# Scores from stacked bfloat16 parts, a ring of four PSUM banks, and new orders of work

## The chip, the cores and the metric

The kernel runs on one core of a Trainium2 chip. The metric is the device time of one execution in microseconds (us), median over several runs. The engines are named as in the profile: PE (TensorE matmuls), PEld (its weight loads), DVE (VectorE), ACT (ScalarE), POOL (GpSimd), SP (SyncE, which here only issues transfers).

## What is computed

Eight sequences of 256 rows by 128 columns, float32, go through three layers: a feed-forward (FFN) layer (IN), attention, and the same FFN layer again (OUT).

```python
x = x + 0.5 * ffn(_layernorm(x))
x = x + attn(_layernorm(x))
x = x + 0.5 * ffn(_layernorm(x))

# attn: 16 heads, 16 features, head width 64, chunks of 128 rows; per head
phi(x) = [1, x / f**0.25, (x outer x) / (sqrt(2) * sqrt(f))]       # f = 16
attn = (phi(q) @ phi(k).T) * mask                                # causal
y = (attn @ v + phi(q) @ S) / (attn.sum(-1) + phi(q) @ z)        # S, z: sums over earlier chunks
# ffn: 9 paths of 32 hidden values, one path chosen per row
x_mixed = mix[0] * x[-1] + mix[1] * x[0] + mix[2] * x[+1]
scores = tanh(x_mixed @ Wo1 + bo1) @ Wo2 + bo2; idx = argmax(scores)
y = layernorm(x + (x_mixed @ W1[idx] + b1[idx]) @ W2[idx] + b2[idx]) * gamma + beta
```

## The kernel before

With two chunks the attention is done directly: the product of the feature maps of a query and a key is 1 + s/4 + s²/32 for s = q·k, which is ((1 + s/4)² + 1)/2. So per head the kernel makes the scores s, squares them with scale and bias, adds one, masks, and multiplies with the values. The factor cancels against the denominator.

Work is cut by sequence n (8), by group g of four heads (4 per sequence), and for the FFN by half j (128 rows). Each engine has an order of its own, written out by hand as a `front`, a `step(k)` run for k = 0 to 7, and a `tail`; `only(task, n)` runs a task if 0 <= n < 8. In a step, tasks of different sequences are interleaved: attention of sequence k-1, the IN layer of k+2 to k+4, the OUT layer of k-4 and k-3. Engines run strictly in these orders and meet at semaphores.

PSUM has eight banks: `S` (four, the scores of one group, one head each), `Dn` (one, the denominator) and the ring `G` (three). Each PE task that ends in the ring calls `fill`, which takes the next bank in turn and waits until its last user has been read out; the reader calls `take`.

PE tasks, by the line under which the profile shows them: `transpose_in` L252, `gate_hidden` L261, `gate_scores` L269, `path_hidden` L275, `transpose_hidden` L282, `path_out` L293, `path_biases` L300, `transpose_seq` L308, `project` L317 (q, k), `project_v` L326, `scores` L339, `values` L356, `sums` L370 (the denominators), `spread_den` L380, `project_out` L392. All are float32 but `spread_den` (bfloat16). A float32 matmul of the program is two MATMUL and two LDWEIGHTS rows in the profile.

Most of them use the whole 128 x 128 array ("full"). Three are narrow in columns, 128 rows by 32 columns, four side by side: `gate_hidden`, `values` and `sums`. `scores` is narrow in rows, four tiles of 32 x 128, one for each head of the group (16 features, the other 16 rows of the tile zeroed in k by `take_k`). `gate_scores` uses 64 rows. In the order before, the shape of the array changes 204 times from one task to the next: 108 times between full and narrow in columns, 47 between full and `scores`, 17 between narrow in columns and `scores`, 25 between full and `gate_scores`, 7 between narrow in columns and `gate_scores`.

Around the scores: ACT copies q and k from the ring to SBUF (`take_q` L691, `take_k` L778 and L779, the two masked copies of k), PE makes 8 float32 matmuls for a group into `S`, ACT squares them in two halves (`square` L742), adds one (`one_more` L751), DVE masks (`mask_scores` L973), POOL adds the two key chunks (`sum_keys` L625), and PE multiplies (`values`, `sums`). DVE also inverts the denominators (`invert_den` L979), multiplies (`divide` L985) and adds the residual (`add_attention` L990); then the OUT layer may start. For one FFN layer of one sequence DVE does the statistics, `side_taps` (L897, L899), `choose_path` (L906 to L914), two `mask_hidden` (L926), `add_paths` (L934 and statistics), `centre_out` (L946) and `scale_out` (L957).

```python
for key in range(NT):
    for r in range(GROUP):
        rows = slice(HALF * r, HALF * (r + 1))
        mm = pe.matmul(S[:, r, P * (1 - key):P * (3 - 2 * key)], k_[rows, P * key:P * (key + 1)],
                       q_[rows, P * key:L], start=True, stop=True)
```

Of the kernel before, what the change touches and what calls it, by code (L numbers as in the profile page):

```python
# [11 lines left out]
P = 128  # L12
NSEQ, L, D = 8, 256, 128
NT = L // P
# [9 lines left out]
NRING = 3  # L24
# [5 lines left out]
FIRST_COLS = {"mix": 3, "pair": 2, "bo1": 1, "bo2": PATHS, "wo2": NT * PATHS, "wo1": DM, "w1": HID}  # L30
# [15 lines left out]
def macaron(nc, x_d, first_d, second_d, qk_d, v_d, o_d, out_d):  # L46
    with ExitStack() as ctx:
# [23 lines left out]
        gamma_half = sb("gamma_half", [P, D])  # L71
        beta_half = sb("beta_half", [P, D])
# [3 lines left out]
        x_att = sb("x_att", [P, NSEQ, NT, D])  # L76
        x_out = sb("x_out", [P, NSEQ, NT, D])
# [6 lines left out]
        moments = per_layer("moments", 3, [P, NT, 2])  # L84
        rstd = per_layer("rstd", 3, [P, NT])
        shift = per_layer("shift", 3, [P, NT])
# [12 lines left out]
        zn = per_layer("zn", 2, [P, NT, D])  # L99
# [9 lines left out]
        qs = [sb(f"qs{i}", [P, 2, L]) for i in range(2)]  # L109
        ks = [sb(f"ks{i}", [P, 2, 2, L]) for i in range(2)]  # L110
# [5 lines left out]
        rden = sb("rden", [P, L])  # L116
        rden_high = sb("rden_high", [P, 2, L], BF16)
        rden_rest = sb("rden_rest", [P, L])
# [3 lines left out]
        S = ps("S", [P, GROUP, 512])  # L122
# [14 lines left out]
        eps_ready = sem("eps_ready")  # L137
        cut_ready = sem("cut_ready")
# [17 lines left out]
        s_filled = sem("s_filled")  # L156
        squared = sem("s_squared")
# [13 lines left out]
        pair = first[:, FIRST_AT["pair"]]  # L171
# [5 lines left out]
        gamma = second[:, SECOND_AT["gamma"]]  # L177
        beta = second[:, SECOND_AT["beta"]]
# [66 lines left out]
        def _(pe):  # L245
# [897 lines left out]
```

## Time and profile before

| | |
|---|---|
| time, median of 3 runs | 279.19 us (277.78 to 279.79) |
| time of the profiled execution | 277.97 us |
| its span, first to last instruction | 276.2 us |
| PE busy, instructions | 251.2 us (91%), 2710 |
| DVE busy | 177.2 us (64%) |
| ACT busy | 164.8 us (60%) |
| POOL busy | 133.2 us (48%) |
| mean granted TensorE clock | 0.991 |

Busy time is the union of an engine's instructions; a matmul's end is modelled, so start-to-start times are the safer reading for PE. The profiled execution's time lies 1.8 us above its span.

### The profile page before, as it was taken

Reading aid. Unit: us, or ns where it says so; the run is one execution under the profiler, and the core shown is the slowest. Engines: PE = TensorE matmul, PEld = TensorE weight load, DVE = VectorE, ACT = ScalarE, POOL = GpSimd, SP = SyncE. Lnnn points to the kernel's source line nnn. Section 1 sums busy time; section 2 is a strip of 40 time slices with the busy share of each in tenths; the row PEclk is TensorE's granted clock in tenths of the full one; section 3 lists DMA queues with packets and bytes.
Section 4 is the critical chain, followed back from the end, with each engine's and each line's share of the span. In section 5 each row is a group of like instructions: output and inputs, shape, how many; then the busy total and the mean of one; then the engine's idle time right before and its main releaser. Section 6 shows DMA issues by size and latency. Waiting matters only on the chain.

```text
span 276.2 us, 6944 instructions
## 1 busy us (share of the span) xinstructions
PE 251.2 (91%) x2710; PEld 171.6 (62%) x2710; DVE 177.2 (64%) x465; ACT 164.8 (60%) x314; POOL 133.2 (48%) x247
## 2 busy tenths in 40 slices
PE   0598879999999999999999999999999998999782
PEld 0266644756676577566766678667666854867671
DVE  2359656774767386567777559666664764787574
ACT  2333759777864985486628764878387647542310
POOL 4612677359245944173345455456374339451412
PEclk9999999999999999999999999999999999999978
DMA  7600000000000000000000000000000000000001
GB/s 240 216 0 1 4 1 0 2 2 2 0 4 2 0 2 2 0 2 1 2 21 1 4 2 19 2 2 0 21 2 1 2 21 0 4 2 0 21 19 38
DMA packets 5023, 4.63 MB, mean 17 GB/s; under 512 B 256, under 2 KB 4480, under 8 KB 4992
## 3 DMA queue, kind: packets, MB, share of 16 engines
q1 hardware_dynamic: 4416, 2.62, 3.2%
q10 hardware_dynamic: 576, 1.57, 1.5%
q8 instruction: 22, 0.36, 0.5%
q14 instruction: 9, 0.07, 0.1%
HBM read 3.14 MB, written 1.05 MB: 15 GB/s over the span
## 4 chain that ended last, share of the span: by engine, by line
PE 75%; POOL 9%; DVE 9%; issue 3%; ACT 2%; DMA 1%; POOLq 0%; DVEq 0%
PE G L356 15%; PE G L392 11%; PE G L326 9%; PE S L339 8%; PE G L293 6%; PE Dn L370 6%; PE G L275 5%; PE G L317 5%; PE G L282 4%; PE G L380 2%; POOL shift L568 2%; POOL rstd L563 2%; PE G L269 1%; PE G L252 1%; PE G L261 1%
## 5 line engine op out<-in xcount | busy, mean ns | idle before, releaser
L625 POOL TENSOR_TENSOR A<-A 128x512 f32<-128x512 f32 x32 | 41.1, 1287 | 72.2 <-ACT A L751 52.7
L742 ACT ACTIVATE A<-S 128x768 f32<-128x768 f32 x64 | 48.1, 806 | 5.3 <-PE S L339 5.3
L356 PE MATMUL G<-A,V 128*32 128x256 f32 (+1 forms) x1024 | 48.6, 328 | 0.1
L973 DVE SCALAR_TENSOR_TENSOR A<-A,causal 128x1024 f32<-128x1024 f32 x32 | 39.8, 1243 | 7.9 <-ACT A L742 7.6
L356 PEld LDWEIGHTS G<-A,V 128*32 128x32 f32 x1024 | 30.1, 110 | 22.4 <-issue 9.5
L985 DVE TENSOR_TENSOR yT<-num,G 128x1024 f32<-128x1024 f32 x16 | 19.5, 1220 | 29.1 <-PE G L380 29.1
L691 ACT ACTIVATE num<-G 128x512 f32<-128x512 f32 x32 | 19.1, 595 | 31.4 <-PE G L356 31.4
L326 PE MATMUL G<-wvT,xaT 128*128 128x512 f32 x64 | 34.0, 614 | 0.0
L392 PE MATMUL G<-woT,yT 128*128 128x128 f32 x256 | 30.6, 278 | 0.0
L339 PE MATMUL S<-qs,ks 32*128 32x128 f32 (+1 forms) x512 | 29.9, 347 | 0.6 <-ACT A L742 0.6
L392 PEld LDWEIGHTS G<-woT,yT 128*128 128x128 f32 x256 | 29.2, 192 | 0.8
L339 PEld LDWEIGHTS S<-qs,ks 32*128 32x128 f32 x512 | 23.1, 184 | 10.2 <-issue 5.7
L293 PE MATMUL G<-second,hT 99*128 99x128 f32 x192 | 26.2, 288 | 0.3 <-DVE hm L926 0.3
L293 PEld LDWEIGHTS G<-second,hT 99*128 99x128 f32 x192 | 24.4, 199 | 2.1 <-DVE hm L926 0.8
L691 ACT ACTIVATE hT<-G 99x384 f32<-99x384 f32 x32 | 15.4, 487 | 16.6 <-PE G L282 16.5
L275 PE MATMUL G<-first,xm 128*128 128x288 f32 x64 | 24.0, 459 | 0.7 <-DVE score L906 0.5
L691 ACT ACTIVATE V<-G 128x512 f32<-128x512 f32 x32 | 19.1, 597 | 6.4 <-PE G L326 6.3
L370 PE MATMUL Dn<-A,head_row 128*32 128x256 f32 x256 | 21.1, 389 | 0.6 <-POOL A L625 0.6
L926 DVE TENSOR_TENSOR hm<-G,hm 128x288 f32<-128x288 f32 x32 | 13.8, 438 | 9.6 <-PE G L275 9.3
L751 ACT ACTIVATE A<-A 128x512 f32<-128x512 f32 x32 | 20.0, 624 | 0.0
L727 ACT ACTIVATE th<-G,first 64x128 f32<-64x128 f32 x16 | 5.8, 362 | 22.8 <-PE G L261 22.8
L282 PE MATMUL G<-ident,hm 128*99 128x128 f32 x96 | 17.3, 293 | 0.9 <-DVE hm L926 0.9
(84 smaller groups left out, 375.6 us busy)
## 6 DMA issues: line engine op xcount, KB each, us to landing
out_dram<-x_out SPq DMA_DIRECT2D x8, 128.0 KB, 1.8
x_in<-in_x_dram SPq DMA_DIRECT2D x1, 640.0 KB, 9.3
second<-in_second_dram ACTq DMA_DIRECT2D x1, 589.5 KB, 4.7
woT<-in_wo_dram SPq DMA_DIRECT2D x1, 512.0 KB, 9.9
wvT<-in_wv_dram ACTq DMA_DIRECT2D x1, 512.0 KB, 8.6
x_in<-in_x_dram SPq DMA_DIRECT2D x1, 256.0 KB, 4.9
wqk<-in_wqk_dram ACTq DMA_DIRECT2D x1, 256.0 KB, 7.5
first<-in_first_dram ACTq DMA_DIRECT2D x1, 176.5 KB, 3.0
```

What stands on the lines that cost most here:

```text
L275: pe.matmul(g_[:, 0:HID], xm[f][n % NX][:, P * j:P * (j + 1)], w1, start=True, stop=True)\
L282: mm = pe.transpose(g_[0:KCH, P * c:P * (c + 1)], hm[f][n % 2][:, j, KCH * c:KCH * (c + 1)], ident[:, :])
L293: mm = pe.matmul(g_[:, D * j:D * (j + 1)], hT[f][n % 2][0:KCH, j, P * c:P * (c + 1)], w2[0:KCH, c, :], start=(c == 0), stop=(c == 2))
L326: pe.matmul(g_[:, :], xaT[n % 2][:, P * (i // 2):P * (i // 2 + 1)], wvT[:, 512 * (i % 2):512 * (i % 2) + 512], start=True, stop=True).then ...
L339: mm = pe.matmul(S[:, r, P * (1 - key):P * (3 - 2 * key)], k_[rows, P * key:P * (key + 1)], q_[rows, P * key:L], start=True, stop=True)
L356: mm = pe.matmul(g_[HALF * j:HALF * (j + 1), L * e + P * key:L * (e + 1)], V[n % NX][:, key, col:col + HALF], a[:, 1:3, j, :] if key == 0 ...
L370: mm = pe.matmul(Dn[HALF * j:HALF * (j + 1), 0:L], head_row[:, g, :], a[:, 1:4:2, j, :], start=(g == 0), stop=(g == NG - 1), skip_group_ch ...
L392: mm = pe.matmul(g_[:, D * i:D * (i + 1)], yT[:, c // 2, c % 2, P * i:P * (i + 1)], woT[:, c, :], start=(c == 0), stop=(c == 2 * NG - 1))
L625: pool.tensor_tensor(a[:, 3, :, :], a[:, 2, :, :], a[:, 0, :, :], ALU.add).then_inc(sum_ready, 1)
L691: return act.activation(out, src, ACT.Copy)
L742: act.activation(a[:, 0:3, pair_, :].rearrange("p b h q -> p h b q"), S[:, pair_, 0:3 * P].rearrange("p h (b q) -> p h b q", q=P), ACT.Squ ...
L973: dve.scalar_tensor_tensor(v, v, 1.0, wide, ALU.add, ALU.mult).then_inc(masked, 1)
```

## The change

**Scores.** q and k are cut into three bfloat16 parts each, whose sum is the float32 value: ACT copies the first part (`first_part`), DVE subtracts it (`split_rest`), POOL rounds the second part (`second_part`), DVE subtracts again (`third_part`). `take_q` and `take_k` go. SP then issues 12 transfers of 128 KB from SBUF to SBUF for each sequence (`restack`), which put six copies of parts of q and of k on 6 x 16 = 96 rows, so that one bfloat16 matmul of 96 rows sums six products of parts. A group has 8 such matmuls, four with 128 columns (second key chunk, into one bank) and four with 256, all on the full array. `S` has three banks instead of four, with a pair of semaphores for each of its two pieces; `square` does 128x512 and then 128x1024 instead of twice 128x768.

**Gate.** `gate_scores` uses all 128 rows, of which 64 are zeros, instead of 64 rows.

**Ring.** `NRING` is 4 instead of 3.

**Buffers.** `x_att` shares memory with `x_mid`, `x_out` with `x_in`, `zn` with `z`, the inverse of the denominator with `den`; gamma and beta are halved in place; small statistics have a buffer for each sequence. `add_paths` waits for the `scale_out` two sequences before.

**Orders.** All five engines have new orders. The attention of a sequence lies one to three steps later than before, its OUT layer two or three steps later: `front` holds the IN layer of sequences 0 to 3 (before, 0 to 2), `tail` the OUT layer of sequences 2 to 7 (before, 4 to 7) and most of the attention of 6 and 7. In a step `values` and `sums` stand next to each other. The shape of the array changes 62 times, always between full and narrow in columns: 8 times in the front, 2 or 4 times in a step, 26 times in the tail.

The diff's core (the order shown is PE's step, new lines only, among lines that stay):

```diff
-NRING = 3
+
+QSLOT = (0, 1, 2, 0, 1, 0)
+KSLOT = (2, 1, 0, 1, 0, 0)
+NSLOT = len(QSLOT)
+STACK_COUNT = 16 * 2 * NSLOT
+NRING = 4
...
-        x_att = sb("x_att", [P, NSEQ, NT, D])
-        x_out = sb("x_out", [P, NSEQ, NT, D])
+        x_att, x_out = x_mid, x_in
...
-        th = per_layer("th", 2, [NT * DM, P])
+        th = per_layer("th", 2, [P, P])
...
+        parts = [sb(f"parts{i}", [P, 2, 3, 2 * L], BF16) for i in range(2)]
+        rest = sb("rest", [P, 2, 2 * L])
+
+        qs = [sb(f"qs{i}", [NSLOT * FEAT, HEADS * L], BF16) for i in range(2)]
+        ks = [sb(f"ks{i}", [NSLOT * FEAT, HEADS * L], BF16) for i in range(2)]
...
-        S = ps("S", [P, GROUP, 512])
+        S = ps("S", [P, 3, 512])
...
-                rows = slice(0, DM * NT)
-                pe.matmul(g_[:, 0:PATHS * NT], th[f][n % 2][:, :], wo2[rows, :], start=True, stop=True)\
-                    .then_inc(done, 1)
+                if f == IN and n == 0:
+                    pe.wait_ge(padding_ready, 1)
+                pe.matmul(g_[:, 0:PATHS * NT], th[f][n % 2][:, :], wo2, start=True, stop=True).then_inc(done, 1)
...
-                    await_drained(pe, "q", n)
-                    await_drained(pe, "k", n)
-                q_, k_ = qs[n % 2][:, g // 2, :], ks[n % 2][:, g % 2, g // 2, :]
+                    pe.wait_ge(stack_loaded[n % 2], STACK_COUNT * (n // 2 + 1))
+                at = [L * (2 * (head % 8) + head // 8) for head in range(GROUP * g, GROUP * (g + 1))]
+                q_, k_ = qs[n % 2], ks[n % 2]
                 if n or g:
-                    pe.wait_ge(squared, 2 * (NG * n + g))
-                for key in range(NT):
-                    for r in range(GROUP):
-                        rows = slice(HALF * r, HALF * (r + 1))
-                        mm = pe.matmul(S[:, r, P * (1 - key):P * (3 - 2 * key)], k_[rows, P * key:P * (key + 1)],
-                                       q_[rows, P * key:L], start=True, stop=True)
-                mm.then_inc(s_filled, 1)
+                    pe.wait_ge(squared[0], NG * n + g)
+                for h, a in enumerate(at):
+                    mm = pe.matmul(S[:, 0, P * h:P * (h + 1)], k_[:, a + P:a + L], q_[:, a + P:a + L],
+                                   start=True, stop=True)
+                mm.then_inc(s_filled[0], 1)
+                if n or g:
+                    pe.wait_ge(squared[1], NG * n + g)
+                for h, a in enumerate(at):
+                    mm = pe.matmul(S[:, 1 + h // 2, L * (h % 2):L * (h % 2 + 1)], k_[:, a:a + P], q_[:, a:a + L],
+                                   start=True, stop=True)
+                mm.then_inc(s_filled[1], 1)
...
             def step(k):
+                only(spread_den, k - 4, 0)
+                only(scores, k - 2, 1)
+                only(transpose_hidden, k - 7, OUT, 1)
+                only(project, k, 1)
+                only(scores, k - 2, 2)
+                only(values, k - 3, 3)
+                only(sums, k - 3, 3)
+                only(values, k - 2, 0)
+                only(sums, k - 2, 0)
+                only(values, k - 2, 1)
+                only(gate_hidden, k - 6, OUT)
+                only(gate_hidden, k + 4, IN)
+                only(sums, k - 2, 1)
+                only(spread_den, k - 4, 1)
+                only(transpose_hidden, k + 3, IN, 1)
+                only(gate_scores, k + 4, IN)
+                only(gate_scores, k - 6, OUT)
+                only(path_hidden, k + 4, IN, 0)
+                only(path_hidden, k - 6, OUT, 0)
+                only(scores, k - 2, 3)
+                only(path_out, k - 7, OUT)
+                only(transpose_in, k - 5, OUT)
+                only(path_out, k + 3, IN)
+                only(path_hidden, k + 4, IN, 1)
+                only(project_out, k - 4)
+                only(path_hidden, k - 6, OUT, 1)
+                only(transpose_seq, k + 1)
+                only(scores, k - 1, 0)
+                only(values, k - 2, 2)
+                only(sums, k - 2, 2)
+                only(transpose_hidden, k + 4, IN, 0)
+                only(transpose_hidden, k - 6, OUT, 0)
+                only(transpose_in, k + 5, IN)
+                only(project, k + 1, 0)
...
+            def restack(n, part, i):
+                sp.wait_ge(part_ready[i][part], n + 1)
+                if n >= 2:
+                    sp.wait_ge(s_filled[0], NG * (n - 1))
+                    sp.wait_ge(s_filled[1], NG * (n - 1))
+                stack, slots = (qs[n % 2], QSLOT) if i == 0 else (ks[n % 2], KSLOT)
+                for j in range(NSLOT):
+                    if slots[j] == part:
+                        sp.dma_start(stack[j:NSLOT * FEAT:NSLOT, :].rearrange("f (r x) -> f r x", r=8),
+                                     parts[n % 2][:, i, part, :]).then_inc(stack_loaded[n % 2], 16)
...
+            def second_part(n, i):
+                await_drained(pool, "qk"[i], n)
+                if n >= 2:
+                    pool.wait_ge(stack_loaded[n % 2], STACK_COUNT * (n // 2))
+                pool.tensor_scalar(parts[n % 2][:, i, 1, :], rest[:, i, :], 1.0, 1.0, ALU.mult, ALU.mult)\
+                    .then_inc(part_ready[i][1], 1)
...
-                for i in range(2):
-                    pair_ = slice(2 * i, 2 * i + 2)
-                    act.activation(a[:, 0:3, pair_, :].rearrange("p b h q -> p h b q"),
-                                   S[:, pair_, 0:3 * P].rearrange("p h (b q) -> p h b q", q=P),
-                                   ACT.Square, bias=1.0, scale=0.25)\
-                        .then_inc(squared, 1)
+                act.activation(a[:, 0, :, :], S[:, 0, :].rearrange("p (h q) -> p h q", q=P), ACT.Square, bias=1.0,
+                               scale=0.25).then_inc(squared[0], 1)
+                act.wait_ge(s_filled[1], m + 1)
+                act.activation(a[:, 1:3, :, :].rearrange("p b h q -> p h b q"),
+                               S[:, 1:3, :].rearrange("p c (h b q) -> p (c h) b q", h=2, b=2),
+                               ACT.Square, bias=1.0, scale=0.25).then_inc(squared[1], 1)
...
-            def take_q(n):
-                g_, done = take(act, "q", n)
-                copy(qs[n % 2][:, :, :], g_[:, :].rearrange("p (c t) -> p c t", c=2)).then_inc(done, 1)
-
-            def take_k(n):
-                g_, done = take(act, "k", n)
-                src = g_[:, :].rearrange("p (c t) -> p c t", c=2)
-                act.activation(ks[n % 2][:, 0, :, :], src, ACT.Copy, scale=pair[:, 0:1])
-                act.activation(ks[n % 2][:, 1, :, :], src, ACT.Copy, scale=pair[:, 1:2]).then_inc(done, 1)
+            def first_part(n, i):
+                g_, _ = take(act, "qk"[i], n)
+                if n >= 2:
+                    act.wait_ge(stack_loaded[n % 2], STACK_COUNT * (n // 2))
+                copy(parts[n % 2][:, i, 0, :], g_[:, :]).then_inc(part_ready[i][0], 1)
...
+            def split_rest(n, i):
+                g_, done = take(dve, "qk"[i], n)
+                dve.wait_ge(part_ready[i][0], n + 1)
+                if n:
+                    dve.wait_ge(part_ready[i][2], n)
+                dve.tensor_tensor(rest[:, i, :], g_[:, :], parts[n % 2][:, i, 0, :], ALU.subtract)\
+                    .then_inc(done, 1)
+
+            def third_part(n, i):
+                dve.wait_ge(part_ready[i][1], n + 1)
+                if n >= 2:
+                    dve.wait_ge(stack_loaded[n % 2], STACK_COUNT * (n // 2))
+                dve.tensor_tensor(parts[n % 2][:, i, 2, :], rest[:, i, :], parts[n % 2][:, i, 1, :],
+                                  ALU.subtract).then_inc(part_ready[i][2], 1)
```

## Rows read from the trace of the kernel before

**Rows 1.** The page: its heading, busy time of each engine, and two rows of 40 slices.
```profile
span 276.2 us, 6944 instructions
PE 251.2 (91%) x2710; PEld 171.6 (62%) x2710; DVE 177.2 (64%) x465; ACT 164.8 (60%) x314; POOL 133.2 (48%) x247
PE   0598879999999999999999999999999998999782
DVE  2359656774767386567777559666664764787574
```

**Rows 2.** Busy time by stretch: stretch, length, engines, granted clock, DMA share, GB/s.
```profile
0.00:40.00 40.00, 25.75 (x145) 17.38 (x145) 22.40 (x96) 17.07 (x37) 20.25 (x76) 1.00 0.23 80
40.00:220.00 180.00, 178.78 (x2074) 120.66 (x2073) 118.16 (x268) 126.45 (x236) 91.06 (x137) 1.00 0.01 4
220.00:276.20 56.20, 46.71 (x497) 33.59 (x495) 36.65 (x102) 21.23 (x42) 21.92 (x35) 0.95 0.05 13
256.80:276.20 19.40, 11.51 (x67) 9.07 (x66) 12.05 (x44) 3.94 (x9) 5.67 (x12) 0.87 0.08 22
```

**Rows 3.** PE in order of time: start, us, task line, names, shapes.
```profile
147.76 1.02 PE L326 MATMUL G<-wvT,xaT 128*128 128x512 f32 x2
148.62 1.03 PE L317 MATMUL G<-xaT,wqk 128*128 128x256 f32 x4
...
151.25 1.51 PE L356 MATMUL G<-A,V 128*32 128x256 f32 x32
152.68 0.57 PE L282 MATMUL G<-ident,hm 128*99 128x128 f32 x3
153.18 0.94 PE L339 MATMUL S<-qs,ks 32*128 32x256 f32 x16
154.05 0.57 PE L282 MATMUL G<-ident,hm 128*99 128x128 f32 x3
154.55 0.64 PE L370 MATMUL Dn<-A,head_row 128*32 128x256 f32 x8
155.12 0.39 PE L380 MATMUL G<-rden_parts,pick_row 128*128 128x256 bf16 x2
155.35 1.02 PE L326 MATMUL G<-wvT,xaT 128*128 128x512 f32 x2
156.31 1.51 PE L356 MATMUL G<-A,V 128*32 128x256 f32 x32
```

**Rows 4.** PE in order of time, where values and sums stand side by side.
```profile
54.22 1.51 PE L356 MATMUL G<-A,V 128*32 128x256 f32 x32
55.54 0.61 PE L370 MATMUL Dn<-A,head_row 128*32 128x256 f32 x8
56.09 0.44 PE L252 MATMUL G<-ident,xn 128*128 128x128 f32 x2
```

**Rows 5.** Groups of instructions by shape: count, busy us, mean ns, idle before.
```profile
L380 PEld LDWEIGHTS G<-rden_parts,pick_row 128*128 128x128 bf16 x32 | 1.9, 98 | 5.4 <-POOL rden_parts L634 2.8 <-issue 2.6
L326 PEld LDWEIGHTS G<-wvT,xaT 128*128 128x128 f32 x64 | 10.5, 189 | 4.4 <-issue 3.2
L985 DVE TENSOR_TENSOR yT<-num,G 128x1024 f32<-128x1024 f32 x16 | 19.5, 1220 | 29.1 <-PE G L380 29.1
L934 DVE TENSOR_TENSOR z<-G,xn 128x256 f32<-128x256 f32 x16 | 6.7, 421 | 11.9 <-PE G L293 11.9
L632 POOL TENSOR_SCALAR rden_high<-rden_rest,minus_after 128x256 bf16<-128x256 f32 x8 | 4.7, 584 | 0.8
L625 POOL TENSOR_TENSOR A<-A 128x512 f32<-128x512 f32 x32 | 41.1, 1287 | 72.2 <-ACT A L751 52.7 <-DVE A L973 19.6
```

**Rows 6.** Issues and queues of transfers: KB each and us to landing; packets and MB.
```profile
out_dram<-x_out SPq DMA_DIRECT2D x8, 128.0 KB, 1.8
q1 hardware_dynamic: 4416, 2.62, 3.2%
```

**Rows 7.** DVE from the first scale_out to the second, busy in this stretch.
```profile
23.83:30.10 6.27, 5.92 (x27) 1.00 0.01 3
```

More of the change, by code:

```diff
@@ L440, in step @@
-                only(project_v, k, 0)
-                only(values, k - 1, 0)
-                only(gate_scores, k + 3, IN)
-                only(project, k, 1)
-                only(path_out, k - 4, OUT)
-                only(scores, k - 1, 3)
-                only(path_out, k + 2, IN)
-                only(path_hidden, k + 3, IN, 0)
-                only(values, k - 1, 1)
-                only(spread_den, k - 2, 1)
-                only(transpose_in, k - 3, OUT)
-                only(sums, k - 1, 1)
@@ L452, in step @@
-                only(transpose_in, k + 4, IN)
-                only(scores, k, 0)
-                only(project_out, k - 2)
-                only(gate_hidden, k - 3, OUT)
-                only(path_hidden, k + 3, IN, 1)
-                only(sums, k - 1, 2)
-                only(values, k - 1, 2)
-                only(project_v, k, 1)
-            def tail():
+                only(scores, k - 2, 2)
+                only(values, k - 3, 3)
+                only(sums, k - 3, 3)
+                only(values, k - 2, 0)
@@ L462, in tail @@
                 gate_scores(4, OUT)
+                values(7, 1)
+                sums(7, 1)
+                transpose_hidden(3, OUT, 1)
+                spread_den(6, 0)
                 path_hidden(4, OUT, 0)
[L464 to L472 removed]
@@ L473, in tail @@
-                spread_den(6, 0)
-                values(7, 0)
-                spread_den(6, 1)
-                scores(7, 3)
-                sums(7, 1)
+                sums(7, 2)
+                path_hidden(4, OUT, 1)
+                spread_den(6, 1)
+                sums(7, 3)
+                path_out(3, OUT)
+                project_out(6)
+                values(7, 2)
+                transpose_hidden(4, OUT, 0)
+                spread_den(7, 0)
                 transpose_in(5, OUT)
+                values(7, 3)
@@ new lines, in tail @@
+            def tail():
+                third_part(7, 1)
+                invert_den(5)
+                divide(4, 1)
+                mask_scores(6, 2)
+                choose_path(2, OUT)
+                mask_hidden(2, OUT, 0)
+                side_taps(3, OUT)
+                add_attention(4)
+                mask_scores(6, 3)
+                norm_in_statistics(4, OUT)
+                add_paths(1, OUT)
+                divide(5, 0)
+                mask_hidden(2, OUT, 1)
+                mask_scores(7, 0)
+                invert_den(6)
+                divide(5, 1)
+                centre_out(1, OUT)
+                mask_scores(7, 1)
+                side_taps(4, OUT)
+                choose_path(3, OUT)
+                mask_scores(7, 2)
+                add_attention(5)
+                norm_in_statistics(5, OUT)
+                mask_hidden(3, OUT, 0)
+                add_paths(2, OUT)
+                mask_hidden(3, OUT, 1)
+                choose_path(4, OUT)
+                mask_scores(7, 3)
@@ L1077, in tail @@
-                add_paths(6, OUT)
-                mask_hidden(7, OUT, 1)
-                centre_out(6, OUT)
+                mask_hidden(6, OUT, 0)
+                side_taps(7, OUT)
+                add_paths(5, OUT)
+                mask_hidden(6, OUT, 1)
+                choose_path(7, OUT)
+                centre_out(5, OUT)
+                mask_hidden(7, OUT, 0)
+                scale_out(4, OUT)
+                mask_hidden(7, OUT, 1)
+                add_paths(6, OUT)
+                centre_out(6, OUT)
@@ L1100 @@
     first[:, FIRST_AT["mix"]] = f["ffn_mix_kernel"].T
-    for u in range(2):
-        first[:, FIRST_AT["pair"].start + u] = _np.arange(P) // FEAT % 2 == u
     first[:, FIRST_AT["bo1"]] = _np.resize(f["ffn_bo1"], P)[:, None]
```

518 lines of the change are left out of this document (317 added, 201 removed).

## The prediction

> **What bounds the kernel now.** I read four views. The page first [rows 1]: PE is busy 251.2 of 276.2 us, and its row of slices stands at nine tenths or more from the seventh slice to the thirty-third, while DVE stands at 64%. Then the busy time by stretch [rows 2]: from 40 to 220 us PE is busy 178.8 of 180 us and no other engine above 126.5. So the middle is PE's, and a saving there counts in full. Of the 25.0 us in which PE is idle, 14.2 lie before 40 us and 9.5 after 220. After the last `project_out` ends, 19.4 us remain, in which PE has 11.5 us of work and DVE 12.0: this end is a chain from engine to engine. Third, PE in order of time [rows 3, 4], because a PE that is busy without a pause can still be slow inside its tasks. What is to be seen there is the distance from one start to the next. One V projection followed by another full task takes 148.62 - 147.76 = 0.86 us, which is what its columns cost; the same task followed by `values` takes 156.31 - 155.35 = 0.96. That is 0.10 us for a change of the array's shape, on the side of the full task. `values` between two full tasks takes 1.43 us, `sums` 0.57, together 2.00 [rows 3]; side by side they take 56.09 - 54.22 = 1.87 [rows 4]. Two edges less save 0.13 us, so an edge costs 0.07 us on the narrow side. The edge full to narrow or back costs 0.17 us, and there are 204 edges of all kinds in 250 us.
>
> **Shape changes.** By the order lists, priced with 0.10 for each full side and 0.07 for each side of `values`, `sums` or `gate_hidden`, the edges before cost: 108 x 0.17 = 18.4; 47 between full and `scores` at 0.10 = 4.7; 17 between narrow and `scores` at 0.07 = 1.2; 25 between full and `gate_scores` at 0.10 = 2.5; 7 x 0.07 = 0.5; sum 27.3 us. What `scores` and `gate_scores` lose on their own side is not in it. After, 62 x 0.17 = 10.5 us. Saved 16.8 us, all on PE. The bounds: if an edge were worth only the 0.07 of the narrow side, 142 x 0.07 = 9.9; if every edge had 0.20 (0.10 on either side), 142 x 0.20 = 28.4.
>
> **Scores.** A task of `scores` takes 154.05 - 153.18 = 0.87 us now. After, it streams 4 x 128 + 4 x 256 = 1536 columns in bfloat16. The nearest row is `spread_den`, two bfloat16 matmuls of 256 columns: 155.35 - 155.12 = 0.23 us [rows 3], 0.45 ns a column, so 0.69 us. Its weight load shows 98 ns against 189 for a float32 one [rows 5], so I expect the loads to hide. If they don't and a 128-column matmul costs as much as one of 256, 8 x 0.115 = 0.92 us. I take 0.69, which saves 32 x 0.18 = 5.8 us, with 0.92 (a loss of 1.6) as the other end. Between rows the saving is small, because before, four float32 tiles ran side by side: the parts do not make the arithmetic cheaper, they take the odd shape away. The Trainium skill ("TensorE: Matmul & The Clock Gate", section on the back-to-back issue gap) speaks against even this: a stream of weight loads and matmuls of 128 columns sustains about 81 ns each. By that rule a task would be 0.32 + 0.46 = 0.78 us and the saving 2.9 us; no row here has a bfloat16 matmul of 128 columns.
>
> `gate_scores` on 128 rows may lose its own drain; 16 short tasks, for which I take 1.2 us (from nothing to 3). PE in all: 16.8 + 5.8 + 1.2 = 23.8 us less, 251.2 - 23.8 = 227.4.
>
> **ACT.** `take_q` and `take_k` go (three 128x512 copies a sequence), two `first_part` come: ACT falls by one copy a sequence. `square` reads the same elements in two pieces. Nothing on the path.
>
> **DVE.** `split_rest` and `third_part` are 32 instructions of 128x512. Between 421 ns for 256 columns and 1220 for 1024 [rows 5] lies 0.69 for 512; 32 x 0.69 = 22 us. DVE goes from 177.2 to 199 us. In the middle PE covers it: DVE has 118 of 180 us there, and even all 22 us more leave it at 140. Without this cover it costs its 22 us.
>
> **POOL.** `second_part`, 16 instructions of 128x512: above 584 ns (256 columns, one input) and below 1287 (512 columns, two inputs) [rows 5]; I take 1.0, 16 us more, 149. Covered likewise.
>
> **Transfers.** Per sequence 12 of 128 KB, 96 in all, 12,288 packets of 1 KB. The queue's 4416 packets took 3.2% of sixteen engines [rows 6], 32 ns each at 0.6 KB; at 32 to 64 ns the new ones take 9 to 18% of the span. A store of 128 KB lands in 1.8 us [rows 6]. `scores` of a sequence comes most of a step after its last part, so some 5 us of landing is hidden. A new wait sits in SP's order: `store(0)` stands ahead of the restacks of sequence 7 and waits for the OUT layer of sequence 0, at the end of DVE's step 7. Queued behind it are all 12 transfers, and `scores(7, 0)` waits for them; but PE has some twenty tasks (about 17 us) of its tail before it. Nothing, as long as 12 transfers land within that.
>
> **Buffers, waits, ring.** Shared x buffers, `z` in place and the halving in place cost no instruction. The added waits (of `add_paths`, of POOL on `spread_den`) are for work two sequences back or a step back. A fourth bank can only loosen; in a middle that is full it gives nothing, and I take nothing.
>
> **Idle of PE.** The new front holds one more IN layer. On DVE one layer is 6.3 us from `scale_out` to `scale_out`, 5.9 of it busy [rows 7]. With `split_rest` it starts the steps about 7 us later, of which the better first order (gate of sequence 0 ahead of the transpose of sequence 1, which now waits) returns about 2, and PE fills some 3 to 4 with that layer's own tasks. Steps 0 and 1 hold more work for DVE than for PE. I take 2 us more idle in front. At the end, after the last `add_attention`, DVE still has five more calls than before (two `mask_hidden`, `choose_path`, `centre_out`, `scale_out`, 0.6 of a layer, 3.6 us), PE 1.6 us more: 2 us more idle. 25.0 + 4 = 29.
>
> **Sum.** 227.4 + 29 = 256.4 us of span; with the 1.8 us around it 258.2, against 277.97 of the same execution: 19.8 less. The median of the runs lies 1.2 above that execution, so the sum is made in its terms, and 258 is what I predict.
>
> **The rivals.**
>
> *The tail goes to DVE.* The tail takes two more OUT layers, which are DVE's: 2 x 5.9 us [rows 7]. In the last 56 us DVE reaches only 36.65 / 56.2 = 65% [rows 2], because each layer is a chain. At that share they cost 18 us, of which the PE work that comes with them fills about half: 9 us more, 267 (262 to 275). For it: DVE is at 199 us, and 199 + 29 is as much as PE's sum. Against it: six layers of different sequences can be interleaved, where now there are four. 2 in 10.
>
> *The bfloat16 scores are slow.* 0.92 us a task gives 7.4 us more, 266. Should 96 rows count as a shape of their own, 64 edges at 0.20 return, 12.8 us, 271. No row has a matmul of 96 rows; against it speaks only that the shapes with an edge of their own here are of 32 and 64 rows and of 32 columns. 1 in 12.
>
> *PE waits less.* The deeper pipeline and the fourth bank fill PE in front and tail; if a third to a half of 29 us went, 244 to 248. Against: the first 8 us wait for the input and the first norm whatever the order. 1 in 10.
>
> *The restack sets the pace (slower than before).* If transfers did not overlap and each took over about 2.3 us, 12 of them would take longer than PE's 28 us a sequence. At 3 us each: 8 x 36 us and 15 us of front, 303. For it: each writes only 16 partitions, which no row shows. Against it: 1.8 us for one of this size, and many may be under way. 1 in 25.
>
> *It doesn't save.* The drains could be cover for something else, for example `values` waiting for POOL or the ring, and the time come back as idle: 276 to 280. Against: the distances repeat to 0.01 us through the whole middle, which waits would not. 1 in 30.
>
> **Numbers.** The forecast holds 0.55, with its own range of 250 to 263 from the ends of the edge price (9.9 to 28.4 around 16.8). The wider range 246 to 271 adds the tail and the slow scores on the upper side and half of the fuller PE below, and leaves out about 2 in 10. Faster by over 1% (about what a measurement of this kernel can tell from no change) 0.91, within 1% 0.05, slower 0.04.
>
> **What the profile would show.** Right: PE busy near 227 us; `scores` tasks 0.69 us from start to start; V projections at 0.86 between full tasks; PE still full from 65 to 235 us, DVE near 199 us, POOL near 149; in the chain that ended last PE above 70%. Wrong: PE idle in the middle with DVE or POOL as releaser; `scores` waiting for a transfer; more than 35 us of PE idle in all; DVE's share over 85% in the tail.

## The result and the profile after

The changed kernel takes 249.25 us (median of 4 runs, 248.42 to 249.39) against 279.26 for the kernel before: ratio 0.8926, 95% interval 0.8892 to 0.8959. Predicted were 258 us and a range of 246 to 271. Where a ratio is given here, executions more than 1.5% above the fastest of their kernel are left out of it, so it can differ from the quotient of the medians.

The page of the changed kernel, the lines that answer to [rows 1], with the granted clock:

```profile
span 247.6 us, 6702 instructions
PE 229.4 (93%) x2454; PEld 169.5 (68%) x2454; DVE 202.1 (82%) x501; ACT 158.4 (64%) x306; POOL 145.0 (59%) x263
PE   0697899999999999999999999999999999999890
DVE  2699879896898798877998776687978698988895
PEclk9999589999999999999999999999999999999997
```

Busy time by stretch, as in [rows 2] (stretch, length, PE, PEld, DVE, ACT, POOL, granted clock, DMA share, GB/s):

```profile
0.00:40.00 40.00, 28.90 (x150) 20.82 (x151) 28.77 (x118) 17.03 (x40) 23.76 (x84) 0.91 0.27 86
40.00:190.00 150.00, 149.71 (x1752) 108.29 (x1751) 125.48 (x241) 116.18 (x216) 91.99 (x131) 1.00 0.30 85
190.00:247.60 57.60, 50.78 (x555) 40.40 (x553) 47.88 (x144) 25.15 (x51) 29.24 (x49) 0.97 0.06 17
```

The span fell by 28.6 us: PE's busy time by 21.8 (forecast 23.8) and its idle time by 6.8, from 25.0 to 18.2 (forecast: up by 4); by [rows 2] and these, 3.1 of the 6.8 lie before 40 us and 2.7 in the last stretch. PE is full from 40 to 190 us although DVE is now busy 125 of these 150 us. One thing is new in the first stretch: the granted clock reads 0.91 on average, and half speed in one of the forty slices.

PE in order of time in a middle step of the changed kernel (start, us, task), the counterpart of [rows 3, 4], and below it a q projection behind a narrow task:

```profile
91.52 1.03 PE L322 MATMUL G<-xaT,wqk 128*128 128x256 f32 x4
92.38 1.02 PE L331 MATMUL G<-wvT,xaT 128*128 128x512 f32 x2
93.24 0.39 PE L342 MATMUL S<-qs,ks 96*128 96x128 bf16 x4
93.47 0.60 PE L348 MATMUL S<-qs,ks 96*128 96x256 bf16 x4
94.00 1.51 PE L365 MATMUL G<-A,V 128*32 128x256 f32 x32
95.32 0.61 PE L379 MATMUL Dn<-A,head_row 128*32 128x256 f32 x8
95.75 1.48 PE L365 MATMUL G<-A,V 128*32 128x256 f32 x32
97.05 0.61 PE L379 MATMUL Dn<-A,head_row 128*32 128x256 f32 x8
97.48 1.48 PE L365 MATMUL G<-A,V 128*32 128x256 f32 x32
98.78 0.61 PE L379 MATMUL Dn<-A,head_row 128*32 128x256 f32 x8
99.33 0.39 PE L389 MATMUL G<-rden_parts,pick_row 128*128 128x256 bf16 x2
99.56 0.49 PE L287 MATMUL G<-ident,hm 128*99 128x128 f32 x3
...
110.03 1.13 PE L322 MATMUL G<-xaT,wqk 128*128 128x256 f32 x4
110.99 0.38 PE L389 MATMUL G<-rden_parts,pick_row 128*128 128x256 bf16 x2
```

V projection 93.24 - 92.38 = 0.86 us. `scores` 94.00 - 93.24 = 0.76 ahead of a narrow task; among full tasks it is 0.66 wherever it stands. Three `values` and three `sums` in a row take 5.33 us; apart they would take 3 x 2.00 = 6.0 by [rows 3]. What a full task pays ahead of a narrow one is as read before, 0.10 us (`scores`, 0.76 against 0.66). The other side was not read before: a float32 task that follows a narrow one pays 0.10 us as well (the q projection at 110.03 takes 0.96 us, the one at 91.52 among full tasks 0.86), a bfloat16 task next to nothing (`spread_den`, 0.23 us at 99.33, 0.22 among full tasks; `scores` 0.67 against 0.66). In the narrow tasks most of the price lies at their end: `values` takes 1.30 us between two narrow tasks (95.75 to 97.05), 1.32 after a full one (94.00 to 95.32), and 1.43 with a full task behind it as well [rows 3]. So into a narrow block and out of it again is 0.33 us with float32 tasks on both sides, twice the 0.17 of the prediction, and 0.24 where a bfloat16 task follows. That the float32 task loses its first weight load, which shows 190 ns against 98 in bfloat16 and could no longer start ahead of the task, fits this; it was not tested by itself.

Groups of instructions by shape (count, busy us, mean ns, idle before) and the issues of transfers, against [rows 5, 6]:

```profile
L342 PE MATMUL S<-qs,ks 96*128 96x128 bf16 x128 | 12.4, 219 | 0.0
L348 PEld LDWEIGHTS S<-qs,ks 96*128 96x128 bf16 x128 | 11.2, 98 | 0.7
L1142 DVE TENSOR_TENSOR rest<-G,parts 128x512 f32<-128x512 f32 x16 | 11.0, 690 | 3.9 <-ACT parts L819 1.3 <-issue 0.9 <-PE G L322 0.8
L1149 DVE TENSOR_TENSOR parts<-rest,parts 128x512 bf16<-128x512 f32 x16 | 11.3, 706 | 0.0
L716 POOL TENSOR_SCALAR parts<-rest 128x512 bf16<-128x512 f32 x16 | 10.0, 624 | 0.9 <-DVE rest L1142 0.9
qs<-parts SPq DMA_DIRECT2D x48, 128.0 KB, 2.3
q1 hardware_dynamic: 18240, 15.21, 21.2%
```

The subtractions cost 0.69 and 0.71 us (taken: 0.69), the rounding on POOL 0.62 (taken: 1.0), a restack lands in 2.3 us, and PE never waits for one.

### The profile page after: what moved, and what is told of

Read it like the earlier page. It is cut to its first block, busy times and chain, and to the rows that moved or that the text cites. A ratio compares the mean times of both kernels' runs of the same rounds, so it can differ in the third digit from the quotient of the medians.

```text
span 247.6 us, 6702 instructions
## 1 busy us (share of the span) xinstructions
PE 229.4 (93%) x2454; PEld 169.5 (68%) x2454; DVE 202.1 (82%) x501; ACT 158.4 (64%) x306; POOL 145.0 (59%) x263
## 3 DMA queue, kind: packets, MB, share of 16 engines
q1 hardware_dynamic: 18240, 15.21, 21.2%
## 4 chain that ended last, share of the span: by engine, by line
PE 84%; DVE 10%; issue 2%; DMA 1%; POOL 1%; ACT 1%; DVEq 0%; POOLq 0%; ACTq 0%
PE G L365 18%; PE G L401 12%; PE G L331 11%; PE G L298 7%; PE G L322 6%; PE Dn L379 6%; PE S L348 6%; PE G L280 5%; PE G L287 4%; PE S L342 3%; PE G L389 2%; PE G L266 1%; PE G L257 1%; DMA x_in<-in_x_dram 1%; PE G L275 1%
## 5 line engine op out<-in xcount | busy, mean ns | idle before, releaser
L732 POOL TENSOR_TENSOR A<-A 128x512 f32<-128x512 f32 x32 | 42.9, 1340 | 57.6 <-DVE A L1135 40.1
L331 PE MATMUL G<-wvT,xaT 128*128 128x512 f32 x64 | 33.0, 596 | 0.1
L871 ACT ACTIVATE A<-S 128x1024 f32<-128x1024 f32 x32 | 32.9, 1028 | 0.0
L401 PEld LDWEIGHTS G<-woT,yT 128*128 128x128 f32 x256 | 29.6, 192 | 2.2 <-issue 1.9
L298 PE MATMUL G<-second,hT 99*128 99x128 f32 x192 | 24.4, 276 | 0.0
L298 PEld LDWEIGHTS G<-second,hT 99*128 99x128 f32 x192 | 23.2, 191 | 1.7 <-issue 1.1
L819 ACT ACTIVATE num<-G 128x512 f32<-128x512 f32 x32 | 18.0, 593 | 9.1 <-PE G L365 9.1
L1160 DVE TENSOR_TENSOR yT<-num,G 128x1024 f32<-128x1024 f32 x16 | 19.4, 1214 | 3.2 <-PE G L389 3.1
L868 ACT ACTIVATE A<-S 128x512 f32<-128x512 f32 x32 | 19.0, 592 | 2.5 <-PE S L342 2.3
L1154 DVE RECIPROCAL den<-den 128x256 f32<-128x256 f32 x8 | 14.0, 1753 | 6.7 <-ACT den L893 6.7
L348 PE MATMUL S<-qs,ks 96*128 96x256 bf16 x128 | 19.2, 273 | 0.0
L287 PEld LDWEIGHTS G<-ident,hm 128*99 128x99 f32 x96 | 12.9, 174 | 7.6 <-issue 4.2
```

What stands on the lines that cost most here:

```text
L287: mm = pe.transpose(g_[0:KCH, P * c:P * (c + 1)], hm[f][n % 2][:, j, KCH * c:KCH * (c + 1)], ident[:, :])
L298: mm = pe.matmul(g_[:, D * j:D * (j + 1)], hT[f][n % 2][0:KCH, j, P * c:P * (c + 1)], w2[0:KCH, c, :], start=(c == 0), stop=(c == 2))
L331: pe.matmul(g_[:, :], xaT[n % 2][:, P * (i // 2):P * (i // 2 + 1)], wvT[:, 512 * (i % 2):512 * (i % 2) + 512], start=True, stop=True).then ...
L348: mm = pe.matmul(S[:, 1 + h // 2, L * (h % 2):L * (h % 2 + 1)], k_[:, a:a + P], q_[:, a:a + L], start=True, stop=True)
L401: mm = pe.matmul(g_[:, D * i:D * (i + 1)], yT[:, c // 2, c % 2, P * i:P * (i + 1)], woT[:, c, :], start=(c == 0), stop=(c == 2 * NG - 1))
L732: pool.tensor_tensor(a[:, 3, :, :], a[:, 2, :, :], a[:, 0, :, :], ALU.add).then_inc(sum_ready, 1)
```

## The experiments

Two theories stood against each other for the part that the prediction missed. Theory A, that of the prediction: PE's work fell, and the fourth bank gives nothing. Theory B: the new orders keep PE fed only because the ring has four banks. Besides, the price of an edge and PE's rule over the pace were to be tested by themselves, and the fall of the clock. One combination was not run: the new scores and the fourth bank in the old orders. (The old scores need four banks for themselves, so they can't have a ring of four beside the denominators' bank.) All times are medians beside runs of the kernel before on the same chip (279.1 to 279.3 us).

**Fewer edges in the kernel before.**

```diff
-                only(sums, k - 1, 0)
                 only(spread_den, k - 2, 0)
                 only(project_v, k, 0)
+                only(sums, k - 1, 0)
                 only(values, k - 1, 0)
...
-                only(values, k - 1, 1)
                 only(spread_den, k - 2, 1)
                 only(transpose_in, k - 3, OUT)
+                only(values, k - 1, 1)
                 only(sums, k - 1, 1)
```

> The kernel before, with nothing changed but PE's step: sums(k-1, 0) is moved behind one spread_den and one V projection to stand next to values(k-1, 0), and values(k-1, 1) behind one spread_den and one transpose to stand next to sums(k-1, 1). Edges between full and narrow tasks go from 108 to 86, full to scores from 47 to 51, narrow to scores from 17 to 13. If an edge costs 0.10 us on the full side and 0.07 on the narrow side and PE sets the pace: 22 x 0.17 - 4 x 0.10 + 4 x 0.07 = 3.6 us less, 275.6 us, ratio 0.987. If the edges only cover waits for other engines: no change, 279, or slower where PE now waits for the later sums.

281.12 us, ratio 1.0058 (1.0016 to 1.0100): not faster, with 22 edges less. PE's rows in order of time show what took them back (in brackets the idle time before and its releaser):

```profile
104.75 1.51 PE L356 MATMUL G<-A,V 128*32 128x256 f32 x32 [0.74 <-DVE hm L926]
106.05 0.64 PE L370 MATMUL Dn<-A,head_row 128*32 128x256 f32 x8
106.62 0.44 PE L252 MATMUL G<-ident,xn 128*128 128x128 f32 x2
...
110.09 5.46 PE L392 MATMUL G<-woT,yT 128*128 128x128 f32 x32 [2.16 <-DVE xm L899]
```

`values` and `sums` together take 1.87 us here, as in [rows 4]. But with one task moved, the ring hands its banks to other tasks: `values` waits for the reader of a `path_hidden`, and `project_out` 2.2 us for `side_taps` to read a transposed input; then it runs 5.5 us long instead of 3.8, so the clock fell as well. On the whole PE's idle time rose from 25.0 to 29.6 us. The rows pay back the edges, and this order did not collect them: with three banks, the bank that a task gets, and with it the reader that it waits for, hangs on the order. Other orders for three banks were not tried.

**The price of an edge.** One small float32 matmul more for 32 tasks: in one kernel in `sums`, ahead of its matmuls, so in the middle of the narrow blocks (the first two lines below), in the other in `project_v`, among full tasks (the last two).

```diff
+                pe.matmul(Dn[:, 384:400], ident[:, :], ident[:, 0:16], start=True, stop=True,
+                          skip_group_check=True)
...
+                pe.matmul(g_[:, 0:16], ident[:, :], ident[:, 0:16], start=True, stop=True,
+                          skip_group_check=True)
```

> The changed kernel with one more tiny float32 matmul on the full array (128 x 128 weights, 16 columns) at the start of each of the 32 sums tasks, into unused columns of the denominators' bank. 28 of them stand between two narrow tasks and add 56 changes of shape. Read against the same fillers among full tasks. If an edge costs 0.17 us: 9.5 us slower than that one, some 264 us. If shape changes were free or hidden: the same time as that one, about 254.

> The changed kernel with the same 32 fillers (float32, 128 x 128 weights, 16 columns), one at the start of each V projection, in the projection's own bank and overwritten by it. No change of shape is added. The control: the fillers' own time, two weight loads of 0.1 us each that little hides, 32 x 0.15 to 0.2 = 5 to 6 us if PE sets the pace, about 254 to 255. If PE had slack, less than 2 us.

261.86 and 255.69 us. (The fillers of the first disturb the sums in their bank, so its denominators are not the reference's; its work is the same.) Against the changed kernel's 249.25 the fillers cost 6.4 us among full tasks, 0.20 each, as expected. The 56 edges cost 6.2 us more, 0.11 each and not 0.17. PE in order of time, first with the fillers in the narrow block, then in the full ones:

```profile
121.40 0.40 PE L378 MATMUL Dn<-ident 128*128 128x16 f32 x2
121.73 0.64 PE L381 MATMUL Dn<-A,head_row 128*32 128x256 f32 x8
122.19 1.48 PE L365 MATMUL G<-A,V 128*32 128x256 f32 x32
123.60 0.40 PE L378 MATMUL Dn<-ident 128*128 128x16 f32 x2
```

```profile
125.92 0.29 PE L333 MATMUL G<-ident 128*128 128x16 f32 x2
126.06 1.10 PE L335 MATMUL G<-wvT,xaT 128*128 128x512 f32 x2
127.00 3.18 PE L405 MATMUL G<-woT,yT 128*128 128x128 f32 x27
```

`values` grows from 1.30 to 1.41 us and `sums` from 0.43 to 0.46; the filler takes 0.33 instead of 0.14. But in the control the V projection behind the filler grows as well, to 0.94: a task this short can't hide the next weight load either. So of 0.33 us for the two edges that [rows 3, 4] gave, 0.09 is what both kernels pay, and 0.24 is left, which for 28 blocks makes 6.7 us. The price from the rows holds where a long task stands on the other side, and there only.

**The ring.**

```diff
-NRING = 4
+NRING = 3
```

> The changed kernel with a ring of three banks instead of four, orders as they are. The prediction gave the fourth bank nothing: 249 to 251 us. The rival, that the bank is what cut PE's idle time from 25.0 to 18.2 us, expects PE to wait again in the front and tail and in the middle too: 256 us or more.

275.72 us (271.54 to 276.23), ratio 0.9783 (0.9675 to 0.9891). The three slower of its four runs had a lower granted clock (0.968 to 0.972, against 0.991), so its cost is read from both ends: 23 us from the runs at 0.99 (271.54 against 248.42), 26 by the medians. Theory B by far. Its page, of a run at 0.968 (275.96 us):

```profile
span 274.2 us, 6703 instructions
PE 242.7 (89%) x2454; PEld 174.7 (64%) x2454; DVE 201.5 (73%) x501; ACT 159.6 (58%) x306; POOL 143.5 (52%) x263
PE   1687888999999999999999997999899789989972
```

What PE waited for in the same run (total us, times, longest):

```profile
PE G L298 <- DVE hm L1085: 3.7, 2, 2.7
PE G L401 <- ACT num L819: 2.5, 1, 2.5
PE G L365 <- ACT hT L819: 2.3, 2, 1.2
...
PE G L331 <- ACT V L819: 1.3, 1, 1.3
...
PE G L331 <- DVE rest L1142: 0.7, 1, 0.7
```

The releasers are the readers of the bank that comes next, and none of them is an operand of the waiting task: a V projection doesn't use what `split_rest` writes. It waits everywhere. The transpose of sequence 0's attention starts at 34.9 us instead of 28.1, that of sequence 7 at 161.0 instead of 148.2, and the last `project_out` at 250.5 instead of 225.2: 7 us up to the first, 6 to the second, 12 to the third, and 1 after it.

Only half of the 26.6 us of span is idle time (31.5 us against 18.2). The other 13.3 are in PE's busy time, 242.7 against 229.4 for the same instructions. Two things are in it. One is the clock: the lower mean, 0.968 for 0.980, stands for some 4 us, and at the start, where the granted clock reads 1.00 in both, a `path_out` at 19.5 us takes 2.6 us that takes 1.5 in the changed kernel. The other is waits too short to leave a gap between the rows:

```profile
101.81 1.08 PE L322 MATMUL G<-xaT,wqk 128*128 128x256 f32 x4
102.92 1.10 PE L331 MATMUL G<-wvT,xaT 128*128 128x512 f32 x2
```

From this q projection to the V projection behind it 1.11 us pass, in the changed kernel 0.86 (91.52 and 92.38). So idle time alone understates what a missing bank costs.

**The orders without the new scores.** The scores, `square` and `mask_scores` of before in the new orders, with `take_q` and `take_k` where the copies of the first parts stood, four buffers each for q and k, no parts and no restack, `S` with four banks and a ring of three.

```diff
-        S = ps("S", [P, 3, 512])
+        S = ps("S", [P, GROUP, 512])
...
-                only(first_part, k + 1, 0)
+                only(take_q, k + 1)
...
-                only(first_part, k + 1, 1)
+                only(take_k, k + 1)
```

> The new orders with the old scores: float32 scores in four tiles of 32 rows, take_q and take_k where the copies of the first parts stood, four buffers for q and k instead of two, no parts, no restack, a score area of four banks and a ring of three. Shape changes 111 (49 between full and scores, 15 between narrow and scores, 47 between full and narrow). Read against the changed kernel with a ring of three. By the edge prices: 49 x 0.10 + 15 x 0.07 - 15 x 0.17 + 32 x (0.87 - 0.66) = 10.1 us more on PE, 19 us less on DVE: about 260. If the orders alone made the whole gain, 250. If the scores' shape made it, 270 or more.

281.47 us (278.86 to 285.77), ratio 1.0054 (1.0016 to 1.0091). The orders alone gain nothing, though they have 111 edges against 204: PE is idle 33.9 us in the profiled execution, one of the longest (span 284.0, busy 250.1). Against the new scores with the same ring of three it is 5.8 us slower by the medians, 7.3 at equal clock (278.86 at 0.990 against 271.54 at 0.991), where 10.1 were expected from PE's rows.

**Who sets the pace.** Every matmul of `scores` twice:

```diff
-                for h, a in enumerate(at):
+                for h, a in list(enumerate(at)) * 2:
```

> The changed kernel with each matmul of scores issued twice (same operands, same place, the second overwrites the first with the same value). scores takes 0.66 us from start to start in the changed kernel, so PE gets 32 x 0.66 = 21 us more. If PE alone sets the pace, 270 us. If DVE (202 us busy of 247.6) or the chain through ACT and DVE sets part of it, part of the 21 us is hidden in the waits: below 265.

268.17 us, 18.9 more; the PE row of its page has 248.6 us busy, 19.2 more, and 17.8 idle against 18.2. All of it came through. (0.66 x 32 is 21.1, and in PE's rows `scores` grew by that; the runs' clock was 0.990 against 0.983 on average, and in the profiled pair of executions the transpose of sequence 1's attention starts at 39.1 us instead of 40.6, which returns most of the rest.) And DVE's subtractions cut to 16 columns:

```diff
-                dve.tensor_tensor(rest[:, i, :], g_[:, :], parts[n % 2][:, i, 0, :], ALU.subtract)\
+                dve.tensor_tensor(rest[:, i, 0:16], g_[:, 0:16], parts[n % 2][:, i, 0, 0:16], ALU.subtract)\
```

> The changed kernel with both of DVE's subtractions for the parts cut to 16 of 512 columns, so the second and third parts are left out of the scores' precision: DVE does about 32 x 0.6 = 19 us less. If PE sets the pace everywhere, no change (249). If DVE sets the front and the tail, where it is 72% and 83% busy, its part there comes back: one or two microseconds in front, at most 3 in all, 246 to 248.

247.14 us: 2.1 less for 16.1 us less DVE work, and at equal clock less still (about 1.7: 247.2 at 0.986 and 246.4 at 0.996, against 249.3 at 0.980 and 248.4 at 0.992). PE's idle time is 18.0 against 18.2. So the change's 22 us on DVE are hidden but for at most 2. On DVE's OUT layers in the tail this run says nothing, since only one of the 32 subtractions lies there.

**The gate on 64 rows again.**

```diff
-                pe.matmul(g_[:, 0:PATHS * NT], th[f][n % 2][:, :], wo2, start=True, stop=True).then_inc(done, 1)
+                pe.matmul(g_[:, 0:PATHS * NT], th[f][n % 2][0:DM * NT, :], wo2[0:DM * NT, :], start=True, stop=True).then_inc(done, 1)
```

> The changed kernel with gate_scores back on 64 rows (the padding rows of zeros left unused). 32 changes between full and gate_scores replace full neighbours; 29 edges more in all (91 instead of 62). With PE setting the pace: gate_scores goes from 0.14 to 0.33 us from start to start, 16 x 0.19 = 3.0 us, and some 26 full neighbours lose 0.10 each, 2.6 us: 5.6 us more, about 255. If only the task itself changes: 252. If these edges were hidden: 249.

251.48 us (250.17 to 252.65), 2.2 more. In order of time:

```profile
81.94 1.02 PE L331 MATMUL G<-wvT,xaT 128*128 128x512 f32 x2
82.89 0.39 PE L275 MATMUL G<-first,th 64*128 64x18 f32 x2
83.21 0.75 PE L280 MATMUL G<-first,xm 128*128 128x288 f32 x2
```

In the changed kernel the same three start at 80.74, 81.61 and 81.75 us: the V projection grows from 0.87 to 0.95 and the gate from 0.14 to 0.32. That is 0.08 + 0.18 = 0.26 a task, 4.2 us for 16, and twice what the medians show. Where the clock reads 1.00 in both, from the transpose of sequence 1's attention (41.5 us here, 40.6 in the changed kernel) to the last `project_out` (228.0 and 225.2), this kernel loses 1.95 us for nine gates, 0.22 each: there the rows hold. The front hides the rest, because its clock took another course: the first tasks stay at half speed to 20.5 us instead of 16.5, and then the granted clock does not fall (1.00 from 20 to 40 us, 0.83 in the changed kernel), though PE has the same wait for DVE, 1.6 us.

**The clock.** In the changed kernel PE waits 1.8 us for DVE at 23 us, and a little later its clock is at the lower of its two levels. PE in order of time, first the changed kernel, then one with four more matmuls in the wait (L259), in `transpose_in(3, IN)` ahead of its fill:

```profile
21.33 1.58 PE L298 MATMUL G<-second,hT 99*128 99x128 f32 x12
24.68 0.42 PE L257 MATMUL G<-ident,xn 128*128 128x128 f32 x2 [1.77 <-DVE hm L1085]
28.80 2.27 PE L280 MATMUL G<-first,xm 128*128 128x288 f32 x4
30.86 1.91 PE L322 MATMUL G<-xaT,wqk 128*128 128x256 f32 x4
```

```profile
22.63 1.89 PE L259 MATMUL Dn<-x_in 128*128 128x256 f32 x8
24.54 0.44 PE L262 MATMUL G<-ident,xn 128*128 128x128 f32 x2
29.32 1.02 PE L327 MATMUL G<-xaT,wqk 128*128 128x256 f32 x4
```

```diff
+                if f == IN and n == 3:
+                    for i in range(4):
+                        pe.matmul(Dn[:, 0:L], wide_row, wide_cols, start=True, stop=True)
```

> The changed kernel with four more float32 matmuls of 256 columns on PE just ahead of the transpose of sequence 3 in the front, where PE waits 1.8 us for DVE and the granted clock then falls to its lower level for some 6 us (their result goes to the denominators' bank, unused). If that wait makes the clock fall, it stays at the upper level, PE's tasks between 27 and 33 us take half as long and the time falls by 1 to 3 us: 246 to 248. If the clock falls for another reason, or DVE sets the front, 249 to 250.

The q projection takes 0.90 us instead of 1.71, the clock reads 1.00 from 20 to 40 us instead of 0.83, and three of four runs are at 247.2 to 247.3 us, the fourth at 250.1 with the clock at 0.997: median 247.30, ratio 0.8905 (0.8839 to 0.8970). That the wait lets the clock fall is likely and not shown: with the wait it fell in the profiled execution of the changed kernel and of five others of these runs, but not in that of the gate on 64 rows. The gain of 2 us lies inside the intervals. Two variants and one step further, DVE's `mask_hidden(2, IN, 0)` ahead of `norm_seq_statistics(0)`, both together, and both with ten and four idle-time matmuls at the start:

```diff
-                norm_seq_statistics(0)
                 mask_hidden(2, IN, 0)
+                norm_seq_statistics(0)
...
+                warm(10)
                 path_biases()
                 transpose_in(0, IN)
+                warm(4)
```

> The changed kernel with one swap in DVE's front: mask_hidden(2, IN, 0), for whose bank PE waits 1.8 us, goes ahead of the statistics of sequence 0's attention. No work is added. PE waits 0.7 us less. If the wait makes the granted clock fall, it falls shorter or not at all: 247 to 248. If the fall does not hang on this wait: 249.

> Both together: DVE's swap and the four matmuls that fill PE's wait ahead of the transpose of sequence 3. If what is gained is the clock alone, no more than the fillers alone gave, 247. If the shorter wait counts by itself: 246.5. With less wait to fill, the fillers may even stand in the way: 248.

> The same with ten float32 matmuls of 128 columns on PE while it waits for its first input and four more while it waits for DVE at 8 us (into the score area, not used). In the changed kernel PE's tasks up to 15 us take about twice as long as later ones of the same shape, though the granted clock reads 1.00. If PE is at its lower level there for want of work, its tasks from 6 to 15 us take half as long and 1 to 2 us are gained: 245 to 246. If DVE and ACT set the start, nothing: 247.

The swap alone 249.27 us (247.29 to 250.81): nothing. Swap and fillers 247.80 (247.36 to 249.13), ratio 0.8881 (0.8846 to 0.8916), five of six runs between 247.4 and 248.0, so a hair below the changed kernel's four. With the warm start 248.87 (247.15 to 250.51). There the first tasks do run at the upper level (`path_biases` 0.8 us instead of 1.4), but PE then waits 1.9 us at 12.5 us, and the clock falls at 15.5, from where the same shapes take twice as long (0.96 us for a `transpose_hidden` that took 0.57): the saving moves on and is lost.

## Why the prediction was right, and where it was not

The time is in the range and on the right side; the forecast was 9 us too high, and the rival "PE waits less" (244 to 248) came nearest. The forecast's own range, 250 to 263, does not follow from its ends: an edge price of 9.9 to 28.4 us around 16.8 gives some 246 to 265, in which 249.25 lies.

*The PE term was right.* Forecast 23.8 us less, measured 21.8. Its parts, added up over both traces from each task's start to the next one's without the idle time: `scores` gave 5.4 us (forecast 5.8; 0.66 us among full tasks and 0.76 ahead of narrow ones, taken 0.69), `gate_scores` 2.2 (forecast 1.2), and all other tasks 14.1, where the edges were put at 16.8. A clock of 0.980 instead of 0.991 (5.0 against 2.5 us of span) takes 2.5 from these, so the edges come out as forecast. In part that is luck: the price was read on the side of a full task that goes over to a narrow one, and the way back, which no row of it showed, happens to cost a float32 task as much and a bfloat16 task nothing.

*The Trainium skill's figure was too high for this kernel.* "TensorE: Matmul & The Clock Gate", section "Back-to-back issue gap", gives some 81 ns for a load and matmul of 128 columns in a stream. Four of them take 93.47 - 93.24 = 0.23 us here, 57 ns each, so the row was the better guide.

*The DVE, POOL and transfer terms were right:* 202.1 us against 199, 145.0 against 149, the new transfers 18% of the DMA engines (21.2% with the 3.2% of before) against 9 to 18, nothing on the path. Leaving out the DVE work gave 2 us at most.

*The failed step is "Buffers, waits, ring": "A fourth bank can only loosen; in a middle that is full it gives nothing, and I take nothing."* It argued from the old order, in which PE is full with three banks, and applied that to new orders. With three banks the new orders and scores take 271.5 to 275.7 us, so taking the bank away costs 23 to 26 of the 30. The chain, as these runs fit together: scores over the whole array let four heads share three banks, so a bank is free; with four banks PE need not wait for the readers of `values`, `sums` and their neighbours; and only then does the time of 142 fewer edges come out at the end, since with three they are saved too and come back as waits. The new orders by themselves gained nothing (1.0054), nor did a small step towards them in the old kernel (1.0058). The prediction summed savings that, in these orders, exist only together. What the bank and the new scores give in the old orders was not run, so how much of the gain the new orders are needed for stays open. The forecast came out near by luck: it took the whole of the edges' price as collected, which is true with the bank and false without it.

*The idle term had the wrong sign.* Forecast 25.0 + 4, measured 18.2. I had the work lists right (the steps start 5.6 us later, at 34.5 us instead of 28.9, where 5 was forecast, net of the better first order) but took no benefit in the front or the tail from the bank. With three banks PE was idle 31.5 us, near the 29 forecast, though in a run at a lower clock. In the tail 18.8 us remain after the end of the last `project_out` (19.4 before), not more, as the extra calls had let me think: DVE is busy 14.7 us of this stretch, where it was 12.05, so they lie in its waits.

*The rivals.* The tail did not go to DVE, though its share is 83% from 190 us on (47.88 of 57.6): from 190 us to the end of the last `project_out` at 228.8, PE is busy all 38.8 us. 96 rows are no shape of their own (0.66 us among full tasks). The restack never shows as a releaser of PE. "It doesn't save", which I had given 1 in 30 for the whole, is what the new orders do without the bank and the new scores; with the scores and without the bank they save 3.5 us by the medians and some 6 at equal clock.

## What to carry to other kernels

Price a change of the array's shape from start-to-start times of the same task with different neighbours; in a kernel whose matmul engine is full these tenths of a microsecond are real and many. But before adding up what a new order saves, count the buffers that the order needs between the producer and its readers: an order and its ring are one edit, and a bank that another edit frees can be worth more than the work that it saves. Test by taking the buffer away, which is one constant.

## What was not expected of the hardware

- In the changed kernel a wait of PE of 1.8 us at 23 us was followed by 7 us in which the granted clock was mostly at its lower level (0.74 from 24 to 28 us, 0.50 from 28 to 32, 0.91 from 32 to 36), worth some 2 us of time; filled with 1.9 us of matmuls, it did not fall. But it did not fall either in the execution with the gate on 64 rows, with a wait of 1.6 us. Executions of one kernel differ in this: 0.980 in three runs of the changed kernel (249.1 to 249.4 us), 0.992 in the fourth (248.4).
- PE's first tasks ran at half speed while the granted clock read 1.00 (0.96 us for a `path_hidden` at 13 us, 0.49 later). With fillers from 1.6 us on they did not. How long this lasts differs too: to 16.5 us in the changed kernel, to 20.5 with the gate on 64 rows, to 24 with three banks. So a reading of 1.00 at the start of this profile is no proof of full speed.
- Entering a full task from a narrow one costs 0.10 us in float32 (a q projection 0.96 against 0.86) and 0.01 in bfloat16 (`scores` 0.67 against 0.66). Leaving a full task for a narrow one costs 0.10 in either type.
